# A buffer for GpSimd's gated rows, and four products with zeros on TensorE in state 14

**Trace summary.** The page is one execution under the profiler, slowest core; times in us unless marked ns, Lnnn a source line. Parts: engine busy times, 40 slices in busy tenths (PEclk is TensorE's granted clock), DMA queues, the critical chain, the costliest instruction groups (busy, mean ns, idle before and its releaser), DMA issues.

```text
span 1589.0 us, 25889 instructions
## 1 busy us (share of the span) xinstructions
PE 1311.6 (83%) x7954; PEld 1070.5 (67%) x7954; DVE 1211.1 (76%) x2155; ACT 783.9 (49%) x1376; POOL 1058.8 (67%) x941
## 2 busy tenths in 40 slices
PE   3676786877867987888787798778799999999998
PEld 1254564565555765656666576767689999999997
DVE  3798999889989889989998987888355555555554
ACT  2666767757866785786786676567000000000000
POOL 2485878798899889989889977988324352222222
PEclk7787899888988899989998999999899999999999
DMA  6212111223044333244324332584976787666672
GB/s 222 74 50 81 43 53 55 60 97 97 22 126 122 122 113 128 83 113 164 103 72 132 111 110 85 179 239 133 318 202 186 201 252 227 199 202 196 200 194 84
DMA packets 129072, 216.60 MB, mean 136 GB/s; under 512 B 17804, under 2 KB 74648, under 8 KB 128808
## 3 DMA queue, kind: packets, MB, share of 16 engines
q1 hardware_dynamic: 110104, 184.12, 37.2%
q0 software_dynamic: 16064, 27.62, 7.1%
q10 hardware_dynamic: 2768, 3.21, 0.7%
HBM read 178.60 MB, written 37.22 MB: 136 GB/s over the span
## 4 chain that ended last, share of the span: by engine, by line
POOL 36%; PE 33%; issue 13%; DVE 11%; ACT 3%; DMA 2%; SPq 2%; POOLq 0%; DVEq 0%; ACTq 0%
POOL dBu L865 24%; PE psum L1653 13%; PE psum L1669 13%; DVE w_sb L1952 5%; POOL rows_d L783 2%; PE psum L1471 2%; POOL gT L719 1%; DVE y L1963 1%; POOL xf L741 1%; POOL rs L682 1%; POOL x L745 1%; POOL xf L728 1%; POOL prod L765 1%; POOL xf L732 1%; POOL out L844 1%
## 5 line engine op out<-in xcount | busy, mean ns | idle before, releaser
L1952 DVE TENSOR_TENSOR_SCAN w_sb<-psum,dBu 128x512 f32<-128x512 f32 x512 | 613.5, 1211 | 97.1 <-ACT psum L1117 47.2
L865 POOL TENSOR_TENSOR dBu<-w_sb,brep 128x512 f32<-128x512 f32 x512 | 654.4, 1340 | 23.6 <-DVE w_sb L2079 10.1
L1117 ACT ACTIVATE psum<-w_sb,aneg 128x512 f32<-128x512 f32 x512 | 348.5, 694 | 162.5 <-DVE w_sb L1952 160.2
L1471 PE MATMUL psum<-ident,w_sb 128*128 128x128 f32 x2048 | 311.2, 301 | 140.8 <-DVE y L1963 91.5
L1471 PEld LDWEIGHTS psum<-ident,w_sb 128*128 128x128 f32 x2048 | 254.9, 154 | 216.3 <-DVE y L1963 129.1
L852 POOL DMA_INDIRECT out<-dBu,token x59 | 92.2, 1563 | 298.5 <-DMA out<-dBu,token 165.2
L1101 ACT ACTIVATE hc<-psum,ct 128x512 f32<-128x512 f32 x256 | 175.0, 684 | 116.2 <-PE psum L1471 88.7
L1480 PE MATMUL psum<-ident,hc 128*128 128x128 f32 x1024 | 174.5, 303 | 42.9 <-ACT hc L1101 32.3
L1480 PEld LDWEIGHTS psum<-ident,hc 128*128 128x128 f32 x1024 | 135.7, 156 | 86.3 <-ACT hc L1101 55.4
L1963 DVE SCALAR_TENSOR_TENSOR y<-psum,ct,y 128x512 f32<-128x512 f32 x240 | 174.6, 727 | 12.1 <-PE psum L1471 11.7
L1653 PE MATMUL psum<-xgT,win 128*128 128x128 f32 x960 | 112.2, 275 | 1.8 <-issue 1.8
(11 more groups left out here) (262 smaller groups left out, 1707.1 us busy)
## 6 DMA issues: line engine op xcount, KB each, us to landing
brep<-b_d SPq DMA_DIRECT2D x128, 256.0 KB, 3.9
win<-in_W SPq DMA_DIRECT2D x30, 1024.0 KB
expert_pieces<-in_W SPq DMA_DIRECT2D x29, 1024.0 KB
expert_pieces<-in_W SPq DMA_DIRECT2D x42, 512.0 KB, 5.1
dBu<-rows_d SPq DMA_DIRECT2D x35, 257.0 KB, 2.7
w_sb<-in_W SPq DMA_DIRECT2D x8, 1024.0 KB, 11.6
xg<-rows_d SPq DMA_DIRECT2D x22, 257.0 KB, 2.7
h_d<-hmod SPq DMA_DIRECT2D x8, 512.0 KB, 3.7
```

What stands on the lines that cost most here:

```text
L865: nc.gpsimd.tensor_tensor(dBu[:, i % RING, :], u[p][:, c, :], brep[:, s % 4, :], ALU.mult).then_inc(s_dBu, 1)
L1117: nc.scalar.activation(dA[:, i % DA_RING, :], dt[p][:, c, :], ACT.Exp, scale=aneg[:, c, s:s + 1]).then_inc(s_dA, 1)
L1471: last = nc.tensor.transpose(T[:, i // DT, c * P:(c + 1) * P], hs[s % 2][:, c, i * P:(i + 1) * P], ident[:, :])
L1952: nc.vector.tensor_tensor_scan(hs[s % 2][:, c, :], dA[:, i % DA_RING, :], dBu[:, (n * UNITS + i) % RING, :], 0.0, ALU.mult, ALU.add).then_ ...
```

**Old kernel.**

| what | value |
|---|---|
| time, median of 3 runs | 1586.14 us (1585.84 to 1590.53) |
| the profiled execution | 1590.85 us, span 1589.0 us |
| busy: TensorE, VectorE, ScalarE, GpSimd | 1311.6, 1211.1, 783.9, 1058.8 us |
| chain that ended last, by engine | GpSimd 36%, TensorE 33%, issue 13%, VectorE 11% |
| granted TensorE clock, whole span | 0.92 |
| granted clock in 840-845, 845-850, 850-855 us | 0.79, 0.53, 1.00 |
| TensorE busy in the same stretches of 5 us | 1.27, 5.00, 5.00 us |

**Computes.**

```python
h = layernorm(x) * (1 + ca) + sa                    # per sequence
xn = rmsnorm(h) * norm_w
xi, z = split(xn @ W_in)                            # 512 + 512
xc = silu(causal_conv(xi) + conv_b)
dt, B, C = split(xc @ W_x); dt = softplus(dt @ W_dt + b_dt)
for s in range(16):                                 # 16 states, scanned over the 512 rows
    state = scan(exp(dt * A[s]), dt * xc * B[:, s]) # state_t = a_t * state_(t-1) + b_t
    y += state * C[:, s]
x1 = x + ga * (h + ((y + D_skip * xc) * silu(z)) @ W_out)
xf = layernorm(x1) * (1 + cb) + sb
w, idx = top_k(xf @ Wg, 2); w = softmax(w)
moe = sum_k w_k * (expert_idx_k(layernorm_e(xf)) + xf)   # 256 -> 1024 relu -> 256
out = x1 + gb * moe
```

**Modification.**

`base_gate` writes its product into one of the two `y` buffers instead of into `xf`, so it has to follow the shift that makes `xf` (`s_xfm`) and the transposes that read the old `y` (`s_yT`), and no longer `o_xhat`. The base moves one state earlier (12 and 13 instead of 13 and 14), `o_xhat` goes to states 13 and 14 instead of 11 and 13. The RMS factor of the next sequence is computed in state 0 instead of in state 15 of the sequence before, and its use on ScalarE (`norm`) goes from one piece in state 0 to two in state 1. The choice of tiles in sequences 3 and 7 moves one state back. One `softplus_in` comes earlier in its slot. For the last stage three loads of rows are issued earlier, two of them waiting for an earlier scan. And in state 14 of sequences 3 to 6 TensorE multiplies a tile of zeros with ones, four times 128x128 by 128x512, and adds the result to the accumulating bank `YT[:, 3, :]` of `hc`.

```diff
--- before.py
+++ after.py
@@ -165,6 +165,7 @@
         ids = sb("ids", [P, NT])
         w2s = sb("w2s", [P, TI])
         lower = sb("lower", [P, P])
+        zeros = sb("zeros", [P, P])
         ones = sb("ones", [P, P])
         cnt_sb = sb("cnt_sb", [P, TI + 1, E])
         thr = sb("thr", [P, 2, E])
@@ -435,6 +436,7 @@
 
             def load(n):
                 after(sp, s_base, n - 3)
+                after(sp, s_xh, n - 3)
                 sp.wait_ge(s_h, n)
                 sp.dma_start(xin[:, :, :], rows(x, n)).then_inc(s_xin, 16)
                 sp.dma_start(**mod_rows(n, 0, 2, modp[:, :, :])).then_inc(s_modp, 16)
@@ -523,7 +525,7 @@
                 elif i % XR == 3:
                     sp.wait_ge(s_yin, BEGIN)
                 else:
-                    sp.wait_ge(s_scan, NB * UNITS)
+                    sp.wait_ge(s_scan, NB * UNITS - NB * UNITS % RING + (2, 2, 3, 3, 4)[i])
                 row = sp.value_load(tab[0:1, 1, t:t + 1], min_val=0, max_val=E * EROWS)
                 sp.dma_start(xgl(t), rows_d[bass.ds(row, P), :]).then_inc(s_cx[i % XR], 16)
 
@@ -623,18 +625,18 @@
                 first_columns(BEGIN)
                 late_rows(BEGIN)
                 late_w1(BEGIN)
+                for t in (BEGIN + 1, BEGIN + 2, BEGIN + 4):
+                    late_rows(t)
                 sp.wait_ge(s_dBu, NB * UNITS)
                 all_w2(5)
                 sp.dma_start(b2_sb, b2.to_broadcast([P, E * D])).then_inc(s_b2, 16)
                 sp.wait_ge(s_dA, NB * UNITS)
                 all_w2(4)
-                late_rows(BEGIN + 1)
                 late_w1(BEGIN + 1)
                 sp.wait_ge(s_tr, NB * UNITS)
                 all_w2(6)
                 all_w2(7)
-                for t in range(BEGIN + 2, BEGIN + XR):
-                    late_rows(t)
+                late_rows(BEGIN + 3)
                 for t in range(BEGIN, TILES):
                     if t + 2 < TILES:
                         late_w1(t + 2)
@@ -652,6 +654,7 @@
             pool.memset(mone[:, :], -1.0)
             pool.memset(ones[:, :], 1.0)
             pool.memset(used[:, :], 0.0)
+            pool.memset(zeros[:, :], 0.0)
             for k in range(2):
                 pool.memset(last_of[:, k:k + 1], float(TABLES[k][1] - 1))
             pool.memset(lower[:, :], 0.0).then_inc(s_id, 1)
@@ -736,13 +739,18 @@
                 rstd_on(ol, 8 * n + 5, 2, mv[:, 2, :, 1], eps[:, 1, 0:TI], ol)
                 shift_on(ol, 8 * n + 7, 2, s_ln3r)
 
+            def gated_rows(n):
+                return y[n % 2 if n < NB - 1 else 0][:, :, :].rearrange("p i (j d) -> p (i j) d", d=D)
+
             def base_gate(n):
-                pool.wait_ge(s_xh, n + 1)
-                nc.gpsimd.tensor_tensor(xf[:, :, :], xf[:, :, :], modo[:, 3, :].unsqueeze(1).to_broadcast([P, TI, D]), ALU.mult).then_inc(ol, 1)
+                pool.wait_ge(s_xfm, n + 1)
+                pool.wait_ge(s_yT, n + 1)
+                after(pool, s_base, n if n == NB - 1 else n - 1)
+                nc.gpsimd.tensor_tensor(gated_rows(n), xf[:, :, :], modo[:, 3, :].unsqueeze(1).to_broadcast([P, TI, D]), ALU.mult).then_inc(ol, 1)
 
             def base_sum(n):
                 pool.wait_ge(ol, 8 * n + 8)
-                nc.gpsimd.tensor_tensor(x1[:, :, :], x1[:, :, :], xf[:, :, :], ALU.add).then_inc(s_base, 1)
+                nc.gpsimd.tensor_tensor(x1[:, :, :], x1[:, :, :], gated_rows(n), ALU.add).then_inc(s_base, 1)
 
             def token_mask(n):
                 pool.wait_ge(s_oh, n + 1)
@@ -884,9 +892,9 @@
                         inputs(n, p, s, has_o, (1, 2, 3))
                     else:
                         inputs(n, p, s, has_o)
-                    if n in (3, 7) and s == 0:
+                    if n in (3, 7) and s == 1:
                         choose(n // 4)
-                    if n in (3, 7) and s == 1:
+                    if n in (3, 7) and s == 2:
                         chosen(n // 4)
                     if n >= 2 and s == 0:
                         send_rows(n - 2, 0, (0, 1))
@@ -900,8 +908,8 @@
                         gate(n - 1, 1 - p, (0, 1))
                     if 4 <= n <= 7 and s == (3 if n == 7 else 6):
                         tile_out(t - 1)
-                    if not has_o and s == 0:
-                        rms(1)
+                    if has_p and s == 0:
+                        rms(n + 1)
                     if not has_o and s == 12:
                         ln1(4, 4, 3)
                     if has_r and s == 6:
@@ -920,17 +928,15 @@
                         tile_out(t)
                     if has_o and s == 12:
                         token_mask(n - 1)
+                        base_gate(n - 1)
                     if has_o and s == 13:
-                        base_gate(n - 1)
+                        base_sum(n - 1)
                     if has_o and s == 14:
-                        base_sum(n - 1)
                         if n in (2, 6):
                             distances(n // 4, n - 1)
                         positions(n - 1)
                     if n in (2, 6) and s == 15:
                         available(n // 4)
-                    if has_r and s == 15:
-                        rms(n + 2)
                     if n == 7 and s == 15:
                         tile_out(LATE + 2)
 
@@ -1030,12 +1036,13 @@
                 if tiles[-1] == TI - 1:
                     last.then_inc(s_sq, 1)
 
-            def norm(n):
+            def norm(n, tiles=range(TI)):
                 act.wait_ge(s_rms, n + 1)
                 after(act, s_bst, 16 * n)
-                for i in range(TI):
+                for i in tiles:
                     last = nc.scalar.activation(xn[:, i, :], hmod[:, i, :], ACT.Copy, scale=rs[:, 3, i:i + 1])
-                last.then_inc(s_xn, 1)
+                if tiles[-1] == TI - 1:
+                    last.then_inc(s_xn, 1)
 
             def norm_t(n, c):
                 act.wait_ge(s_xntp, n + 1)
@@ -1278,6 +1285,8 @@
                     times_c_before(n, p, s, 0, has_o)
                     if 4 <= n <= 6 and s == 0:
                         tile_hin(t - 1, 0)
+                    if has_p and s == 1:
+                        norm(n + 1, (0, 1))
                     if has_p and s == 3:
                         norm_t(n + 1, 1)
                     if n >= 3 and s == 8:
@@ -1285,14 +1294,14 @@
                     if n >= 3 and s == 9:
                         tile_hin(t if n < 7 else LATE + 1, 1)
                         tile_id(t if n < 7 else LATE + 1)
-                    if has_o and s == 11:
-                        o_xhat(n - 1, (0, 1))
-                    if has_o and s == 13:
-                        o_xhat(n - 1, (2, 3))
+                    if has_p and s == 11:
+                        softplus_in(n + 1, 1 - p, 0, not has_o)
                     if has_p and s == 12:
                         softplus_exp(n + 1, 1 - p, 1)
                     if has_p and s == 13:
                         softplus_exp(n + 1, 1 - p, 3)
+                    if has_o and s in (13, 14):
+                        o_xhat(n - 1, (2 * s - 26, 2 * s - 25))
                     if has_p and s == 15:
                         z_in(n + 1, 1 - p, 3, not has_o)
                     if has_p and s == 10:
@@ -1305,10 +1314,8 @@
                     decays(n, p, s, (2,), has_o)
                     if not has_o and s == 0:
                         squares(1, range(TI))
-                    if not has_o and s == 1:
-                        norm(1)
-                    if has_o and has_p and s == 0:
-                        norm(n + 1)
+                    if has_p and s == 1:
+                        norm(n + 1, (2, 3))
                     if n in (3, 7) and s == 1:
                         one_hots(n // 4)
                     if n in (3, 7) and s == 3:
@@ -1320,7 +1327,6 @@
                     if has_o and s == 8:
                         o_norm(n - 1, (0, 1))
                     if has_p and s == 11:
-                        softplus_in(n + 1, 1 - p, 0, not has_o)
                         softplus_exp(n + 1, 1 - p, 0)
                     if n == 7 and s == 11:
                         tile_xin(LATE + 2)
@@ -1481,6 +1487,12 @@
                                             start=(s == 0 and c == 0), stop=(s == NS - 1), is_transpose=True,
                                             skip_group_check=True)
                 last.then_inc(s_acc, 1)
+
+            def add_zeros(count):
+
+                for i in range(count):
+                    nc.tensor.matmul(YT[:, DT + 1, :], zeros[:, :], ones[:, :].unsqueeze(1).to_broadcast([P, DT * 2, P]),
+                                     start=False, stop=False, skip_group_check=True)
 
             def y_t(n):
                 pe.wait_ge(s_y, DT * NS * (n + 1))
@@ -1753,6 +1765,7 @@
                     if 3 <= n <= 6 and s == 14:
                         pe.wait_ge(s_z, (n + 1) * CH + 3)
                         tile_x(t + 1)
+                        add_zeros(4)
```

(2 more changed lines are left out.)

**After the run.** The kernel needs nearly the same time, 0.34% less.

The changed kernel takes 1583.62 us (median), the kernel before 1588.78 us in the same runs: ratio 0.9966, 95% interval 0.9954 to 0.9979. That is faster by 0.34%, about 5 us, and not the 18 us that were forecast. One of the fourteen runs of the changed kernel took 1782.25 us at a granted clock of 0.718 and is left out of the ratio. The profiled execution took 1585.96 us, its span is 1584.2 us.

A forecast was written before the change was run, and what follows sets the result against it. The prediction took GpSimd to hold the chain from state 9 to a sequence's end; 1586.1 us less 18 us, mostly from GpSimd's lost wait, the rest near zero, gave about 1568 us, range 1553 to 1585.

The forecast's parts named there:

- a wait that GpSimd loses: GpSimd's gated product on xf waits until ScalarE has normalised xf into xrow: 35.2 us in seven sequences, forecast to go away.
- scans no longer wait for dBu: From state 9 to a sequence's end GpSimd's dBu products feed VectorE's scans, which wait 30.9 us for them in all.
- Seven sequences times 2.6 us is 18 us: GpSimd enters state 14 about 5 us earlier; about 2 to 3 us of each 5 us should reach the end.
- the later RMS factor: The next sequence's RMS computed later: put at zero.
- the earlier row loads for the last stage: Row loads issued earlier ahead of the last stage: put at zero.
- the price: Four 128x512 products with zeros on TensorE cost 3.8 us and fit into its idle stretch of 4.42 us.
- the idle stretch that GpSimd's gain would leave: TensorE's idle stretch where the zeros go shrinks by about 1.7 us, to 2.7 us, as GpSimd comes earlier.
- the balance: Zeros' delay of the transposes and clock gain taken as nearly equal: no more than 2 us in four sequences.
- a push of 1 us: The zeros delay TensorE's transposes behind them by about 1 us.
- 1.6 us that the clock gives back: If the zeros keep TensorE's granted clock at 1.0, records behind the idle stretch get about 1.6 us back.
- The way to a slower kernel: Zeros push transposes 3.8 us in each of four sequences, VectorE swallows most of GpSimd's gain: about 1594 us; slower 0.11.

**Why the prediction was wrong.**

The prediction forecast 1568 us as the time before less 18 us, mostly for a wait that GpSimd loses. Measured were 5 us.

The main cause of the measured outcome: the pieces of work that were moved along with the buffer and the zeros took back more than the buffer gave. The kernel before with the buffer alone took 1579.4 us, 9.4 us less than 1588.8. With the moved pieces on top, and still without the zeros, it took 1590.0 us, 10.6 us more. The zeros then gave 6.3 us: 1583.6 us. The largest of the moved pieces that were put back is one line: `softplus_in` of chunk 0 moved ahead of the decay of chunk 2 in state 11. There ScalarE waits for TensorE's projection (1.60 us in sequence 2, 1.3 to 3.3 us in each of seven), the decay behind it comes late, and a scan on VectorE waits for it (1.53 us in sequence 2). With that line alone put back the kernel took 1576.5 us, 7.1 us less.

Point by point:

- GpSimd's wait disappears and scans no longer wait for dBu: right. The scans' waits for GpSimd fell from 29.5 to 2.4 us. But GpSimd then waited 18.1 us at the starts of five sequences for VectorE, so about half of the 35.2 us that it no longer waited went into another wait.
- "Seven sequences times 2.6 us is 18 us": this step failed. The mechanism was right, the term about twice too large; the buffer by itself measured 9.4 us. It took half of GpSimd's wait as gain and had no term for VectorE's own operations becoming longer. VectorE did small operations in that wait, and once GpSimd works through it they are held: in the kernel with the buffer alone the median of one rose from 0.14 to 1.39 us, of another from 0.13 to 0.88 us, 13.1 us in seven sequences on an engine that was nine tenths busy. There VectorE idled for 23.5 us less in the body and was busy for 13.3 us more, so the body ended 10.2 us earlier. That the missing half went into these operations is read from the traces and was not isolated by a run.
- The moved pieces: also a failed step, and the larger one. The prediction put the later RMS factor (computed in state 0, no longer in state 15 of the sequence before) and the earlier row loads for the last stage at zero and did not price the moved `softplus_in` at all. The first was worth 4.8 us when it alone was put back, the last 7.1 us; the row loads alone 2.3 us, which the intervals do not separate, though in the traces the way from the last state of the body into the last stage is 3.2 us longer on average with the new order. Together the three gave 7.9 us (1575.7 us). In the body the first and the last overlap: with all three put back it ends only 0.2 us earlier than with the line of `softplus_in` alone. What they delay in common stays open. The other moved pieces were not tried alone.
- The zeros: the price was right (3.8 us forecast, 3.60 us in the trace), and so was the idle stretch that GpSimd's gain would leave (2.7 us forecast, 2.65 to 3.26 us in four sequences without the zeros). The failed part is the balance. It set a push of 1 us against 1.6 us that the clock gives back and called the two nearly equal. The push did not come: in sequence 5 the bank that the transposes need became free at 842.45 us, 0.2 us before they began behind the zeros. The gain by the granted clock came whole: 6.3 us by the medians, and in the traces 1.1, 0.9, 1.7 and 2.1 us at the ends of the four sequences.
- The way to a slower kernel that the prediction named, zeros without an idle stretch, did not occur. The thing that did cost time was not among its rivals.

**What to carry to other kernels.**

When a change moves several pieces of work along with its main idea, price each moved piece on the engine that it is moved on: a piece that has to wait, put ahead of one that the critical engine needs, delays that one by its own wait and its own length, as ScalarE, which works in order, showed here. Before counting an engine's idle time as gain, look at what the other engines did in it. And where TensorE idles for a few microseconds ahead of dense work, products that change nothing can be worth their place, provided that they end by about the time when the real work may start, as they did here.

**What the runs showed of the hardware that was not expected.**

VectorE's operations on 128x4 elements can take as long as a large operation of GpSimd beside them: 1.89 us for a `TENSOR_SCALAR` and 0.87 us for a `TENSOR_TENSOR` that take 0.14 and 0.13 us while GpSimd is idle, each ending within 0.05 us of the end of a GpSimd product. The Trainium skill, page SBUF — State Buffer, section Who interferes with whom, states that a VectorE instruction with two SBUF inputs contends with a GpSimd instruction that reads SBUF; by that rule the `TENSOR_TENSOR` contends with the dBu product beside it, and the trace agrees, with 0.13 us grown to 0.87 us.

At the end of sequence 5 TensorE's granted clock fell behind an idle stretch of 2.65 us (to 0.79 in the 8 us that hold the records behind it) as it had behind one of 4.42 us (0.53 in the worst 5 us), and the longer stretch did not always cost more. Behind 4.42 us in the kernel before, sixteen records took 2.14, 2.55 and 3.55 us in the sequences 3 to 5. Without the zeros, behind 2.65, 2.84 and 2.65 us, they took 3.33, 2.62 and 3.32 us; with the stretch filled by zeros 1.95 us each time.
